# Split expert weights kept on chip, the output gate moved to the sums, b2 folded into the b3 rows

## The edit

The split w1 and w2 of each expert stay on chip: experts 0 to 2 in one buffer, 3 to 7 in memory that the attention buffers give back, and GpSimd splits 8 times, not 16. All of w3 is loaded once, unscaled, and the output gate is applied by ScalarE when it takes the sums out of PSUM. From visit 3 on, VectorE reads the second layer from PSUM and computes max(h, -b2) * cw in one instruction; in visits 0 to 2 ScalarE still takes bias and relu, and VectorE subtracts b2 again. What is then missing, w3[e] applied to b2[e], is added to b3: eight fp32 products and some GpSimd work in the attention stage make 32 rows, and the term of the third layer with these rows and the gate rows is an fp32r product over 32 rows, not an fp32 product over 8. The rows of cw are written four times as parts for that. The third layer itself is as it was, one fp32 product.

```diff
-            sp.dma_start(b3_sb[:, :], b3).then_inc(late_in, 16)
+            for k in range(4):
+                sp.dma_start(b3_rows[k * NX:(k + 1) * NX, :], b3).then_inc(b3_in, 16)
+            sp.dma_start(w3_sb[:, :, :], w3.rearrange("n d o -> d n o")).then_inc(w3_in, 16)
+            sp.dma_start(b2T[:, :, None], b2.rearrange("n (d u) -> d n u", u=1), allow_slow_non_contiguous=True).then_inc(b12_in, 16)
+            sp.dma_start(b1T[:, :, None], b1.rearrange("n (d u) -> d n u", u=1), allow_slow_non_contiguous=True).then_inc(b12_in, 16)
...
-                if v >= 2 and v + 3 < VISITS:
+                if v >= 2 and v + 3 < NX:
...
+            def bias_columns():
+
+                pool.wait_ge(b12_in, 32)
+                link(nc.gpsimd.memset(b2_diag[:, :, :, :], 0.0))
+                link(nc.gpsimd.affine_select(out=b2_diag[:, :, :, :], in_=b2_diag[:, :, :, :], compare_op=ALU.not_equal,
+                                             fill=1.0, base=0, pattern=[[1, NX], [0, 4], [-1, NX]],
+                                             channel_multiplier=0))
+                link(nc.gpsimd.tensor_scalar(b2_neg[:, :], b2T[:, :], -1.0, None, ALU.mult))
+                nc.gpsimd.tensor_tensor(b2_diag[:, :, :, :], b2_diag[:, :, :, :],
+                                        b2T[:, :, None, None].to_broadcast([P, NX, 4, NX]), ALU.mult).then_inc(b2_rdy, 1)
...
+            def bias_rows():
+
+                pool.wait_ge(b3_in, 16 * 4)
+                pool.wait_ge(b3_raw, 1)
+                whole, hi, lo = b3_whole[:, 0, :], b3_halves[:, 0, :], b3_halves[:, 1, :]
+                link(nc.gpsimd.tensor_tensor(whole, b3_whole[:, 1, :], b3_rows[:, :], ALU.add))
+                link(nc.gpsimd.tensor_scalar(hi, whole, 0.0, None, ALU.add))
+                link(nc.gpsimd.tensor_tensor(lo, whole, hi.bitcast(f32), ALU.subtract))
+                link(nc.gpsimd.tensor_scalar(b3_whole[:, 0, :], hi.bitcast(f32), b3_mask[:, 0:1], None, ALU.mult))
+                link(nc.gpsimd.tensor_scalar(b3_whole[:, 1, :], lo.bitcast(f32), b3_mask[:, 1:2], None, ALU.mult))
+                nc.gpsimd.tensor_tensor(b3_stack[:, :], b3_whole[:, 0, :], b3_whole[:, 1, :],
+                                        ALU.add).then_inc(b3_rdy, 1)
...
-            def split_weights(v):
-
-                part, slot = v % 3, v % 2
-                pool.wait_ge(w_slot[slot], 16 * 2 * (v // 2 + 1))
-                if v >= 3:
-                    pool.wait_ge(h2_mm, 2 * (v - 3) + 2)
+            def split_weights(e):
+
+                slot = e % 2
+                pool.wait_ge(w_slot[slot], 16 * 2 * (e // 2 + 1))
+                if e == 3:
+                    pool.wait_ge(av_mm, STEPS)
                 whole = w12[:, slot, :, :].rearrange("p l n -> p (l n)")
-                hi, lo = (w12_parts[:, part, half, :, :].rearrange("p l n -> p (l n)") for half in range(2))
+                hi, lo = ((w12_first[:, e, half, :, :] if e < 3 else w12_later[:, e - 3, half, :, :]
+                           ).rearrange("p l n -> p (l n)") for half in range(2))
                 nc.gpsimd.tensor_tensor(hi, whole, zeros[:, 0:1].to_broadcast([P, 2 * O]), ALU.add).then_inc(w_hi, 1)
-                pool.wait_ge(w_hi, v + 1)
+                pool.wait_ge(w_hi, e + 1)
                 nc.gpsimd.tensor_tensor(lo, whole, hi.bitcast(f32), ALU.subtract).then_inc(w_split, 1)
...
-            for v in range(5, VISITS):
-                split_weights(v)
-                scale_last(v - 1)
-                if v in (5, 6):
-                    split_rows(GB + v - 5)
-            scale_last(VISITS - 1)
+            for e in range(5, NX):
+                split_weights(e)
+                if e in (5, 6):
+                    split_rows(GB + e - 5)
...
+            act.wait_ge(b3_mm, 1)
+            nc.scalar.copy(b3_whole[:, 1, :], B3_SUM).then_inc(b3_raw, 1)
...
+            def gate_stack(b):
+
+                if b > 0:
+                    act.wait_ge(h3_mm, 2)
+                for g in range(b * GB, (b + 1) * GB):
+                    ins = nc.scalar.copy(cw_parts[:, g % GB, :], ps[0:4 * NX, cwT_bank(g), :])
+                ins.then_inc(cw_split, 1)
...
-                nc.scalar.copy(hT[:, cols(g)], ps[:, 4 + g, :]).then_inc(accT_rdy, 1)
+                nc.scalar.activation(hT[:, cols(g)], ps[:, 4 + g, :], ACT.Identity, bias=zeros[:, 0:1],
+                                     scale=gb_cols[:, 2, g // GB:g // GB + 1]).then_inc(accT_rdy, 1)
...
+            def other_layer(s, j):
+
+                if s < ASIDE:
+                    hidden2(s, j)
...
             act.wait_ge(b12_in, 32)
             hidden1(0, 0)
             gate_columns(0)
             hidden1(0, 1)
+            gate_stack(0)
             for s in range(VISITS):
                 if s + 1 < VISITS:
                     hidden1(s + 1, 0)
-                hidden2(s, 0)
+                other_layer(s, 0)
...
             def weigh(v, j):
 
-                dve.wait_ge(h2_rdy, 2 * v + j + 1)
+                e, tok = v % NX, slice(j * W, (j + 1) * W)
                 if j == 0:
                     dve.wait_ge(cw_all[v % 3], 16 * (v // 3 + 1))
-                nc.vector.tensor_tensor(h2(v, j), h2(v, j), cw_rows(v)[:, j * W:(j + 1) * W],
-                                        ALU.mult).then_inc(h2_scaled, 1)
+                if v < ASIDE:
+                    dve.wait_ge(h2_rdy, 2 * v + j + 1)
+                    nc.vector.scalar_tensor_tensor(h2(v, j), h2(v, j), b2T[:, e:e + 1], cw_rows(v)[:, tok],
+                                                   ALU.subtract, ALU.mult).then_inc(h2_scaled, 1)
+                else:
+                    dve.wait_ge(h2_mm, 2 * v + j + 1)
+                    if v >= 4:
+                        dve.wait_ge(h3_mm, 2 * (v - 4) + j + 1)
+                    nc.vector.scalar_tensor_tensor(h2(v, j), ps[:, 2 + j, :], b2_neg[:, e:e + 1], cw_rows(v)[:, tok],
+                                                   ALU.max, ALU.mult).then_inc(h2_scaled, 1)
...
-                nc.vector.tensor_tensor(cw[:, at, :], r_b[:, at, :], pr[:, at, :], ALU.add).then_inc(cw_rdy, 1)
+                link(nc.vector.tensor_tensor(cw[:, at, 0, :], r_b[:, at, :], pr[:, at, :], ALU.add))
+                link(nc.vector.tensor_copy(cw[:, at, 1::2, :].bitcast(f32r),
+                                           cw[:, at, 0:1, :].to_broadcast([P, KT, 2, NX])))
+                nc.vector.tensor_tensor(cw[:, at, 2, :], cw[:, at, 0, :], cw[:, at, 1, :], ALU.subtract).then_inc(cw_rdy, 1)
...
+            def weighs(s, j, late):
+
+                if late and 1 <= s < ASIDE:
+                    weigh(s - 1, j)
+                if not late and ASIDE <= s < VISITS:
+                    weigh(s, j)
+
             for s in range(VISITS + 1):
+                if s == ASIDE:
+                    weigh(s - 1, 0)
+                    weigh(s - 1, 1)
+                weighs(s, 0, False)
                 if s + 1 < VISITS:
                     split_h1(s + 1, 0)
-                if s >= 1:
-                    weigh(s - 1, 0)
+                weighs(s, 0, True)
...
+            def bias_products(first):
+
+                if first == 0:
+                    pe.wait_ge(w3_in, 16)
+                    pe.wait_ge(b2_rdy, 1)
+                    pe.wait_ge(q_hi, G)
+                for e in range(first, first + NX // 2):
+                    ins = mm(B3_SUM, b2_diag[:, e, :, :].rearrange("p k n -> p (k n)"), w3_sb[:, e, :],
+                             start=(e == 0), stop=(e == NX - 1))
+                if first > 0:
+                    ins.then_inc(b3_mm, 1)
...
+                if i in (15, 16):
+                    bias_products((i - 15) * NX // 2)
             pe.wait_ge(v_rdy, G)
+            pe.wait_ge(b3_raw, 1)
             pe.wait_ge(stacks_set, 2)
             pe.wait_ge(bvo_rdy, 1)
...
                 pe.wait_ge(h1_split, 2 * v + j + 1)
-                if v >= 1:
+                if 1 <= v <= ASIDE:
                     pe.wait_ge(h2_rdy, 2 * (v - 1) + j + 1)
+                if v > ASIDE:
+                    pe.wait_ge(h2_scaled, 2 * (v - 1) + j + 1)
                 for n, (wp, sp) in enumerate(((0, 0), (0, 1), (1, 0))):
-                    ins = mm(ps[:, 2 + j, :], w12_parts[:, v % 3, wp, 1, :], h1_parts[:, sp, tokens(v, j)],
...
                     pe.wait_ge(b3_rdy, 1)
-                    pe.wait_ge(cwT_rdy, GB * (b + 1))
-                    mm(ps[:, 4 + g, :], b3g[:, b, :], cwT[:, cols(g)], start=True, stop=False)
-                pe.wait_ge(w3_rdy, v + 1)
+                    pe.wait_ge(cw_split, b + 1)
+                    mm(ps[:, 4 + g, :], b3_stack[:, :], cw_parts[:, j, :], start=True, stop=False)
                 pe.wait_ge(h2_scaled, 2 * v + j + 1)
-                mm(ps[:, 4 + g, :], w3g[:, v % 4, :], h2(v, j), start=False, stop=(e == NX - 1)).then_inc(h3_mm, 1)
+                mm(ps[:, 4 + g, :], w3_sb[:, e, :], h2(v, j), start=False, stop=(e == NX - 1)).then_inc(h3_mm, 1)
```

(110 more changed lines are left out.)

20 lines of the change are left out of this document (removed).

## The program it belongs to

```python
def ffn(x, gate_w, gate_b, w1, b1, w2, b2, w3, b3):      # E = 8, K = 2
    probs = softmax(x @ gate_w.T + gate_b)
    _, topi = top_k(probs, K)
    onehot = one_hot(topi, E)
    cw = einsum('bske,bsk->bse', onehot, probs[..., :K])
    out = 0
    for e in range(E):
        h = relu(x @ w1[e] + b1[e])
        h = relu(h @ w2[e] + b2[e])
        h = h @ w3[e] + b3[e]
        out = out + cw[..., e:e + 1] * h
    return out

mod = (silu(c) @ wmod).reshape(B, 6, 1, -1)
sa, ca, ga, sb, cb, gb = (mod[:, m] for m in range(6))
ga, gb = (sign(g) * maximum(abs(g), 0.25) for g in (ga, gb))
x = x + ga * attn(layernorm(x) * (1 + ca) + sa)
x = x + gb * ffn(layernorm(x) * (1 + cb) + sb)
```

## Baseline

| | before |
|---|---|
| median of 3 runs | 449.1 us (447.83 to 452.42) |
| profiled execution, its time | 452.0 us |
| profiled execution, its span | 450.1 us |
| PE busy | 428.8 us (95%) |
| DVE busy | 393.8 us (88%) |
| ACT busy | 361.5 us (80%) |
| POOL busy | 159.3 us (35%) |
| DMA | 22.77 MB |

### One profiled run, no edit

How to read it: one execution, slowest core, us unless ns; L and a number is a source line. 1 busy time by engine, 2 the same in 40 slices (tenths; PEclk the granted TensorE clock), 3 DMA queues, 4 the chain that set the end, 5 groups by cost and what they waited for, 6 DMA issues and landing times.

```text
span 450.1 us, 9986 instructions
## 1 busy us (share of the span) xinstructions
PE 428.8 (95%) x3662; PEld 172.0 (38%) x3662; DVE 393.8 (88%) x516; ACT 361.5 (80%) x561; POOL 159.3 (35%) x320
## 2 busy tenths in 40 slices
PE   8797999999999999999999999999999999989996
PEld 8543222222222222222222222222254475755663
DVE  4799899999999999999999999999964589787574
ACT  1774798989989899888999989989877585777782
POOL 5872776131331221421212112122125146745420
PEclk9998899999999999999999999999998799999999
DMA  5134011202112032130212212120000043426443
GB/s 159 30 46 68 4 27 22 38 10 39 22 26 34 13 39 41 27 51 16 38 37 30 30 17 39 19 31 8 6 7 5 1 164 123 123 79 194 123 149 90
DMA packets 26314, 22.77 MB, mean 51 GB/s; under 512 B 8804, under 2 KB 21130, under 8 KB 26266
## 3 DMA queue, kind: packets, MB, share of 16 engines
q1 hardware_dynamic: 23178, 20.99, 21.6%
q0 software_dynamic: 2528, 0.43, 0.6%
q10 hardware_dynamic: 560, 0.72, 0.5%
HBM read 13.33 MB, written 1.11 MB: 32 GB/s over the span
## 4 chain that ended last, share of the span: by engine, by line
DVE 56%; PE 31%; POOL 4%; issue 4%; ACT 2%; DMA 1%; DVEq 0%; ACTq 0%; POOLq 0%
DVE tile_max L782 49%; PE ps L1111 7%; PE ps L1201 5%; PE ps L1097 4%; PE ps L1177 4%; PE ps L1187 3%; PE ps L1079 3%; DVE xn L775 1%; DVE neg_max L789 1%; DMA x_sb<-in_L_attn_qkv_dram 1%; POOL rstd L418 1%; PE ps L1025 1%; DVE stats L760 1%; DVE h2T L852 1%; ACT probs L662 1%
## 5 line engine op out<-in xcount | busy, mean ns | idle before, releaser
L782 DVE TENSOR_REDUCE tile_max<-ps 128x2 f32<-128x1024 f32 x256 | 295.7, 1216 | 7.8 <-PE ps L1079 7.7
L662 ACT ACTIVATE probs<-ps 128x1024 f32<-128x1024 f32 x341 | 265.0, 808 | 41.1 <-PE ps L1097 36.3
L1111 PE MATMUL ps<-probs,VS 128*9 128x256 f32 x2048 | 144.8, 386 | 0.0
L1097 PE MATMUL ps<-QS,KS 51*128 51x512 bf16 x512 | 137.3, 389 | 1.5 <-ACT probs L662 0.7
L1079 PE MATMUL ps<-KS,QS 48*128 48x512 bf16 x512 | 119.3, 388 | 10.3 <-DVE tile_max L782 4.9
L1111 PEld LDWEIGHTS ps<-probs,VS 128*9 128x9 f32 x2048 | 39.6, 90 | 80.3 <-issue 52.4
L447 POOL DMA_DIRECT2D QS<-max_rows x64 | 35.6, 557 | 82.5 <-ACT max_rows L639 82.5
L1097 PEld LDWEIGHTS ps<-QS,KS 51*128 51x128 bf16 x512 | 34.0, 94 | 66.5 <-issue 34.4
L1079 PEld LDWEIGHTS ps<-KS,QS 48*128 48x128 bf16 x512 | 25.6, 93 | 77.8 <-DVE tile_max L782 48.7
L437 POOL TENSOR_TENSOR max_parts<-neg_max,zeros 128x8 bf16<-128x8 f32 x32 | 6.3, 196 | 119.3 <-DVE neg_max L789 119.2
L844 DVE TENSOR_TENSOR h_parts<-h1T,h_parts 128x512 fp32r<-128x512 f32 x32 | 23.0, 723 | 17.7 <-ACT h_parts L700 17.7
(11 more groups left out here) (134 smaller groups left out, 346.6 us busy)
## 6 DMA issues: line engine op xcount, KB each, us to landing
q_parts<-cw_rows_dram SPq DMA_DIRECT2D x16, 512.0 KB, 4.1
w<-in_L_ffn_w_dram SPq DMA_DIRECT2D x32, 64.0 KB, 3.1
attnT<-o_sb SPq DMA_DIRECT2D x126, 8.0 KB
KS<-k_parts SPq DMA_DIRECT2D x30, 48.0 KB
QS<-q_parts SPq DMA_DIRECT2D x30, 48.0 KB
x_sb<-in_L_attn_qkv_dram SPq DMA_DIRECT2D x4, 256.0 KB, 5.3
QS<-max_rows POOLq DMA_DIRECT2D x64, 3.0 KB, 1.8
w3s<-in_L_ffn_w_dram SPq DMA_DIRECT2D x16, 64.0 KB, 1.9
```

The lines of the kernel that those rows point to most:

```text
L662: nc.scalar.activation(probs[:, first % NH:first % NH + wide, :], ps[:, bank:bank + wide, :], ACT.Exp, scale=SCALE).then_inc(probs_rdy, wide)
L782: nc.vector.tensor_reduce(tile_max[:, (i // KT) % 4, i % KT, :], ps[:, bank:bank + 2, :], AX.X, ALU.max).then_inc(tile_done, 1)
L1097: mm(ps[:, ST0 + h % 3, :], KS[r:r + ROWS, slot, kt * P:(kt + 1) * P], QS[r:r + ROWS, slot, half * HALF:(half + 1) * HALF], start=True, st ...
L1111: ins = mm(ps[c * 32:c * 32 + D + 1, AV, 0:QW], VS[:, 2 * n + a, kt, 0:D + 1], probs[:, (2 * i + a) % NH, q * QW:(q + 1) * QW], start=(kt ...
```

## Forecast, written ahead of the run

The prediction took TensorE alone to bound the expert stage from about 379 us to the drain, with VectorE in the chain in the ramp before. It summed -1.6 + 0.8 + 0.6 = -0.2 us to 448.9 us, range 445 to 453.

## On the chip

New time over old: 1.0153, so slower.

| | before | after |
|---|---|---|
| median, lowest to highest (4 runs each) | 449.65 us (447.83 to 452.42) | 456.74 us (455.12 to 458.52) |
| ratio, 95% interval | | 1.0153 [1.0083, 1.0223] |
| profiled execution, its time | 452.0 us | 457.79 us |
| profiled execution, its span | 450.1 us | 456.0 us |
| mean granted clock of that execution | 0.981 | 0.974 |

The account below looks back on a forecast made before the run.

Parts of the forecast that it names:

- 0.6 us should show: In attention: eight added bias products, about 1.6 us of TensorE against a 0.85 us wait for VectorE, add 0.6 us.
- The strongest way to the other side: Attention: bias products and early loads delay row maxima about 4 us, ending at 453 us; slower by over 1% given 0.17.
- 0.8 us: Ramp before 379 us: second copy of the gate rows on ScalarE and two small VectorE operations add 0.8 us.
- Work of engines that wait for TensorE counts as nothing: Expert stage from about 379 us: work removed from ScalarE and GpSimd, and loads, were counted as saving nothing.
- -1.6 us for the b3 term after the ramp: TensorE-bound stretch after 379 us: two b3 terms fall from 1.05 to 0.23 us each, taking 1.6 us off.

## Looking back

### Why the prediction was wrong

The main cause of the measured 7.1 us is TensorE's granted clock, which is low at the head of attention in the profile after the change and was not in the one before. In the profile after the change TensorE waits 3.42 us ahead of the first row scores, then runs at half clock until 33 us, and the first join of row maxima comes 4.6 us late, which attention hardly makes up. In the profile before it waited 1.78 us there and kept the full clock. A second, smaller loss is a wait in the ramp of the expert stage: VectorE's layer norm runs between longer GpSimd instructions, TensorE waits 3.45 us for it instead of 0.84, the ramp is 2.3 us longer, and the clock fell behind this wait too. With 14 more small products put into the first wait the changed kernel took 451.27 us, with GpSimd made to wait in the ramp 452.08 us, and with both 448.07 us; with both waits still there, and only the second copy of the first gate rows and its b3 term left out, it took 455.15 us beside them.

Only a part of the 7.1 us is what the change does to a typical run. The kernel before took 453.86 us in the median of 52 further runs, and the four runs that the change was set against had 449.65: about 4 us are that draw, and it goes with the clock too (448 us at a mean clock of 0.992, 457 at 0.970). Side by side on another chip the change took 455.22 us (11 runs) and the kernel before 453.63 us (27 runs), 1.6 us or 0.4%. What the change does for certain is to take away the runs at a high clock: none of its 15 runs had a mean clock above 0.983, while 15 of 52 runs of the kernel before did. That the others of these 52 had the early low clock is not shown, as only one run of the kernel before was profiled. What speaks for it is that with 14 more small products in its first wait, and nothing else changed, the kernel before had 0.985 or more in all of 11 runs and took 450.22 us, and with its 7 small products taken out 454.24 us.

The steps of the prediction, one by one:

- **"0.6 us should show" in attention, for eight bias products against a wait of TensorE.** This is the step that failed, with 4.5 us in its place at the end of attention. The products themselves took 2.1 us of TensorE and not 1.6, as the row of 0.39 us is one product, which the trace lists as two instructions, and not two products; but the joins around them came only 0.05 and at most 0.2 us later for it. The loss came earlier, from a term that the sum did not have: what TensorE's wait ahead of the first scores does to its clock. The rows were priced as if the clock stayed at 1.00.
- **The strongest way to the other side**, about 4 us more in the row maxima through the bias products and the loads ahead of the first keys. The place was right, the mechanism was not, and that the size agrees with the 4.6 us is luck. The first keys still land 1.9 us after their issue. With loads and products in place and only small products put into the wait, the first join came at 30.98 us.
- **What made the wait longer**, 3.42 us and not 1.78. Only 0.45 us are surely the change: two of the four gate rows ahead of the wait went (0.69 us, not 1.14). Two other differences of the two profiles come and go from run to run, in both kernels. TensorE began this stretch at 15.02 us and not at 15.51; but it began it at 15.12 and 15.08 us in the kernel before with its small products raised to 21 or taken out, and at 15.54 and 15.66 in two runs of the changed kernel with edits in the expert stage alone. And a small GpSimd instruction ahead of the keys took 0.79 us and not 0.26, so that the keys were issued 0.52 us later; it took 0.80 in those two runs of the kernel before, and 0.27 in those two of the changed kernel. In the last two the first wait was only 2.33 and 1.99 us, the clock fell all the same, and the first join came at 34.09 and 33.88 us. So the early low clock is in all four profiles of the changed kernel without more small products; why 1.99 us brought it and 1.78 did not is open.
- **"0.8 us" in the ramp, from the second copy of the gate rows and two small VectorE operations.** The copies delay VectorE by 0.95 us, so this price was about right, but the ramp got 2.3 us longer. What the sum did not have is the layer norm, 3.71 us instead of 2.80, and GpSimd's small step ahead of it. With the copies and their b3 term left out the ramp was 0.96 us shorter, the layer norm still took 3.71 us, TensorE's wait for it was 4.5 us, and what was gained was lost again behind it at the lower clock: 455.15 us.
- **Work of engines that wait for TensorE counts as nothing.** True after the ramp, wrong in it: taking a 0.46 us product from GpSimd put a 1.26 us instruction into its place beside VectorE's, and VectorE's layer norm took 0.91 us longer. That GpSimd's instructions are what lengthens it is shown, as it took 1.12 us with GpSimd waiting; that their order makes the 0.91 us is read from the two traces. The Trainium skill, SBUF — State Buffer, section "SBUF: two separate sides", calls the port pair that VectorE and GpSimd share "an exclusive lock, not a bandwidth split"; the trace agrees with that rule: 2.80 us beside 2.85 us of GpSimd, 3.71 beside 3.62, 1.12 with GpSimd waiting.
- **-1.6 us for the b3 term after the ramp.** The mechanism was right, the size was off: 0.42 us a term and not 0.23, so 2 x 0.63 = 1.3 us. In the profile after the change TensorE needs the same time behind the ramp as before all the same (66.5 us to the end of its third layers, 66.4 before), because the products after the second wait run at the lower clock: the first and second layer behind it took 1.63 and 1.48 us, against 0.94 and 0.85 at 1.00. In a second profile of the changed kernel the clock stayed at 1.00 behind the same wait, and from the ramp to the end it took 69.8 us, against 71.5 in the first and 71.2 before: there the saving shows. Why one b3 term costs 0.42 us is open.

### What to carry to other kernels

Before a change is priced, ask what it does to the waits of TensorE, not only to its work: less work ahead of a wait makes the wait longer, and if the clock falls, what comes next takes nearly twice as long (2.08 us and not 1.13 for a projection here). Fill such a wait with small products, or shorten what it waits for. And where VectorE works beside GpSimd on SBUF, look at which instructions stand side by side and not at the sum of their busy times; moving GpSimd's splits behind the layer norm took TensorE's wait from 3.45 to 0.86 us without taking any work away. And before a difference of two profiles is put down to a change, see in further runs whether it comes and goes by itself, as two of the three parts of the longer wait did here.

### What the runs showed of the hardware

The mean granted clock orders most runs of the kernel before: 447.69 and 448.18 us at 0.992, 453.69 to 454.45 us at 0.977, 456.67 to 457.11 us at 0.970, on one chip, with one run at 0.974 that took 457.63 us. A difference of a few tenths of a per cent between two kernels of this kind says little without it.

Of the 25 windows of 2 us from 14 to 64 us of the changed kernel 21 show a granted clock of 0.50 or 1.00; the other four lie where it changes. The kernel before had such a stretch too, at 42 to 48 us, behind a stretch in which TensorE was busy for 1.15 to 1.55 of every 2 us and had no wait over 0.85 us. Nor does the length of a wait alone tell whether the clock falls. Ahead of the first scores it fell with waits of 1.99, 2.33, 3.26, 3.42 and 4.39 us and not with 1.78; in the ramp it fell with waits of 3.45, 3.49 and 4.53 us and stayed at 1.00 with one of 3.46. The Trainium skill, TensorE: Matmul & The Clock Gate, section "What's actually happening", says that "the default state is throttled, and activity releases the throttle"; the trace agrees in that 0.50 came after the idle 18 to 22 us and 1.00 was back at 34 us, after a stretch in which TensorE was busy throughout.
